# Gated linear attention beside a top-two expert layer: recurrence work regrouped around the table change, eight slots a step, norm rows ahead of the sort

## The chip, the cores and the metric

One core of one Trainium2 chip runs the kernel. The time is device microseconds of one execution. The kernel before has a median of 604.32 us over three runs (603.98 to 606.22); the profiled execution took 605.33 us, of which 603.0 us are the span from its first to its last instruction.

## The reference

The input is x of 32 x 256 tokens with 128 values each. The kernel treats it as 64 tiles of 128 tokens, in 16 blocks of four tiles.

```python
xn = layernorm(x)                                  # no weights
# attention branch: 16 heads, key size 4, value size 8
q, k = xn @ Wq, xn @ Wk * DK**-0.5
log_gate = log_sigmoid(xn @ Wg1 @ Wg2) / 16
v, gate = xn @ Wv, silu(xn @ Wg + bg)
state = state * exp(log_gate) + k v^T ; o = q state      # scan over 256 tokens
s = gate * headnorm(o) @ Wo
# expert branch: 8 experts, hidden 256
top-2 of xn @ router_w.T, softmax over the two
y = sum of weight_e * (gelu(xn @ w1[e]) @ w2[e]) over the two experts
out = x + s * silu(y)
```

## The kernel before

The program has one instruction list per engine, written out by hand; each engine runs its list in order, and semaphores tie the lists together. There is no planner: the order in which the calls stand is the order of execution.

**Start.** DVE takes statistics of all tiles (`stats_of`, `spread`), GpSimd makes `rstd`, DVE `shift`, ScalarE writes normalised rows (`normal`), TensorE turns them (`turn_x`, into two PSUM banks in turn), ScalarE and DVE split the turned block into a high and a low half (`keep_turned`, `low`), and TensorE makes router logits (`logits`). For each of four groups of 16 tiles, DVE finds the two experts of every token (`top_two`) and its place in a list sorted by pair of experts (`places`), with a count from TensorE (`count_group`). GpSimd then sends every row to its place in device memory with one indirect DMA per tile (`send`, 64 of them). `tile_table` and `slot_table` work out which experts each of the 91 slots of 128 sorted tokens has; the DMA queue stores padding rows and, when all sends have landed, begins to load slots. There are ten slot buffers (`RING`): the load of slot u+10 waits until the result of slot u has been sent back.

**Steps.** The main part has `STEPS` = 18 steps of eight places, e = 0 to 7. `units(k, e, ahead)` says which expert slot has its turn at a place; slots begin in step 3 and with `UNITS` = 7 the last place of a step has none. At the place of slot u TensorE does `up(u)` and `down(u-1)`, ScalarE `gelu(u)` and `weigh_first(u-1)`, DVE `add_second(u-1)`. Pairs of slots are turned three places ahead of the first of the pair (`turn_slots`, the first thing in a place), and GpSimd sends a result back four places behind (`send_back`, the first thing in a place of its list).

Among these stands the recurrence of the attention branch. In step k, TensorE makes the projections of block k+1 (`project`, places `PROJ_SLOTS`), the decay sums of block k (`decay`, place 6), the state products of block k-1 (`past_sums`, `cross`, and `states` in places `STATE_SLOTS`, one PSUM bank), and the output products of block k-2 (`wo`, place 6). At place 6 ScalarE copies the `wo` product (L520) and then runs `exponentials`: it loads the table set with Exp and Ln by name (L446), and makes `o_ln`, `kg_neg`, `e_neg`, `e_pos`, `span_dec`, `o_r` and `kg_neg` again. The set for gelu or tanh comes back by an automatic load at the next function that needs it. `key_decay`, `query_decay` and `outer` need the exponentials; they run on DVE for the first `LENT` = 3 blocks and on GpSimd after.

**End.** When all results have landed, the DMA queue loads them back by block (`load_back`, `BACK` = 4 buffers), `gate_back` multiplies (even blocks DVE, odd GpSimd), `add_back` adds to x, and `store` writes. `last_pass` says at which place each block does this: from place 4 of step 16 on, two blocks a place, and block 15 at the very end.

## Time and profile before

| | |
|---|---|
| median of three runs | 604.32 us |
| profiled execution, its span | 605.33 us, 603.0 us |
| TensorE matmul, weight load busy | 67%, 46% |
| DVE, ScalarE, GpSimd busy | 59%, 48%, 47% |
| mean granted TensorE clock | 0.90 of 2.4 GHz |
| chain that ended last: TensorE, issue, GpSimd, DVE, ScalarE | 40%, 22%, 15%, 12%, 5% |

Busy shares are averages over a start (to about 164 us), thirteen steps with expert slots and a tail (from about 553 us). A bracket behind a row of a timeline gives how long its engine had stood idle and what released it. A table load appears as ACT_TABLE_LOAD at the line of the call that needs it.

### The profile page before, as it was taken

How to read it: one execution, taken by the hardware profiler on the slowest of the kernel's cores; microseconds unless marked ns; L12 is line 12 of the kernel's file. 1: busy time of each engine (PE TensorE's matmuls, PEld its weight loads, DVE VectorE, ACT ScalarE, POOL GpSimd, SP SyncE). 2: the span in 40 equal slices, each digit the busy share in tenths (PEclk: the TensorE clock that was granted, in tenths of full speed). 3: DMA queues.
4: the chain of work that ended last, by engine and by line, in shares of the span. 5: the costliest groups of instructions: out<-in, count | busy, mean ns of one | idle time of the engine just before them, and what ended most of it. 6: DMA issues, size and time to landing. Idle time of an engine off the chain costs nothing.

```text
span 603.0 us, 11641 instructions
## 1 busy us (share of the span) xinstructions
PE 402.8 (67%) x3037; PEld 279.2 (46%) x3037; DVE 355.3 (59%) x817; ACT 291.6 (48%) x612; POOL 281.8 (47%) x309
## 2 busy tenths in 40 slices
PE   0143435266697979797979797979797979786320
PEld 0033212122465656565656565656565656574110
DVE  7857365765575656555555555656555556573772
ACT  0454328225447473747374637463747374734200
POOL 5505777770004444444445444545454445455441
PEclk9999999996899989889998999999889999897655
DMA  5941111232100111111111111111101111100494
GB/s 164 268 126 35 52 55 49 65 109 60 36 3 28 36 33 32 32 31 34 34 28 32 32 38 29 31 32 36 32 28 37 32 32 33 34 23 15 144 281 143
DMA packets 49854, 35.77 MB, mean 59 GB/s; under 512 B 6730, under 2 KB 45267, under 8 KB 49795
## 3 DMA queue, kind: packets, MB, share of 16 engines
q1 hardware_dynamic: 44834, 24.77, 14.8%
q0 software_dynamic: 4960, 10.27, 5.4%
q8 instruction: 31, 0.51, 0.3%
q14 instruction: 29, 0.23, 0.1%
HBM read 16.87 MB, written 18.14 MB: 58 GB/s over the span
## 4 chain that ended last, share of the span: by engine, by line
PE 40%; issue 22%; POOL 15%; DVE 12%; ACT 5%; DMA 3%; SPq 1%; POOLq 0%; DVEq 0%; ACTq 0%
PE state_ps L975 10%; PE y_ps L1042 8%; POOL mixed L396 7%; POOL kv L289 2%; PE h_ps L1032 2%; DMA back<-mixed 2%; POOL q_dec L300 2%; PE misc_ps L918 2%; ACT row L424 2%; PE h_ps L1033 2%; PE h_ps L1034 2%; PE misc_ps L919 2%; PE misc_ps L920 2%; PE misc_ps L999 2%; DVE stats L582 2%
## 5 line engine op out<-in xcount | busy, mean ns | idle before, releaser
L396 POOL DMA_INDIRECT mixed<-silu,slot x91 | 92.8, 1020 | 195.8 <-DVE silu L835 183.8
L1042 PE MATMUL y_ps<-w_sb,h_act 128*128 x728 | 101.5, 283 | 0.1
L826 DVE SCALAR_TENSOR_TENSOR mix<-y_ps,slot,ya 128x128 f32<-128x128 f32 x91 | 31.9, 351 | 103.5 <-ACT ya L480 103.5
L1042 PEld LDWEIGHTS y_ps<-w_sb,h_act 128*128 128x128 f32 x728 | 89.7, 194 | 0.5 <-issue 0.2
L975 PE MATMUL state_ps<-kv,tri 128*128 128x512 f32 x128 | 81.0, 719 | 11.5 <-issue 6.2
L382 POOL DMA_INDIRECT slots<-row,place_u x64 | 65.8, 1027 | 38.6 <-DVE place_u L705 20.0
L443 ACT ACTIVATE proj<-misc_ps 128x448 f32<-128x448 f32 x64 | 34.8, 543 | 91.9 <-PE misc_ps L954 91.5
L475 ACT ACTIVATE h_act<-h_ps 128x512 f32<-128x512 f32 x91 | 54.3, 597 | 45.2 <-PE h_ps L1034 44.6
L1032 PE MATMUL h_ps<-slot_t,w_hi 128*128 128x128 f16 x364 | 71.0, 227 | 0.8 <-issue 0.8
L1033 PE MATMUL h_ps<-slot_t,w_hi 128*128 128x128 f16 x364 | 70.6, 226 | 0.0
L1034 PE MATMUL h_ps<-slot_t,w_lo 128*128 128x128 f16 x364 | 70.3, 226 | 0.0
L770 DVE TENSOR_TENSOR qs<-state_ps,q_dec 128x512 f32<-128x512 f32 x64 | 44.2, 691 | 43.1 <-PE state_ps L975 32.1
L289 POOL TENSOR_TENSOR kv<-k_dec,proj 128x512 f32<-128x512 f32 x52 | 56.2, 1081 | 1.8
L999 PE MATMUL misc_ps<-proj,k_dec 128*64 128x128 f32 x64 | 10.3, 408 | 69.2 <-POOL q_dec L300 56.9
L480 ACT ACTIVATE ya<-y_ps,slot 128x128 f32<-128x128 f32 x91 | 33.5, 368 | 28.9 <-PE y_ps L1042 28.9
L778 DVE TENSOR_REDUCE o<-qs 128x128 f32<-128x512 f32 x64 | 43.9, 686 | 2.2
L1032 PEld LDWEIGHTS h_ps<-slot_t,w_hi 128*128 x364 | 37.0, 102 | 7.1 <-issue 4.3
L1033 PEld LDWEIGHTS h_ps<-slot_t,w_hi 128*128 x364 | 37.0, 102 | 5.4 <-issue 4.6
L999 PEld LDWEIGHTS misc_ps<-proj,k_dec 128*64 128x64 f32 x64 | 4.8, 187 | 71.5 <-issue 71.5
L1034 PEld LDWEIGHTS h_ps<-slot_t,w_lo 128*128 x364 | 37.1, 102 | 0.1
L424 ACT ACTIVATE row<-xs,shift,rstd 128x128 f32<-128x128 f32 x64 | 26.1, 482 | 18.1 <-DVE shift L604 18.1
L975 PEld LDWEIGHTS state_ps<-kv,tri 128*128 128x128 f32 x128 | 24.7, 227 | 19.1 <-issue 14.5
(217 smaller groups left out, 836.2 us busy)
## 6 DMA issues: line engine op xcount, KB each, us to landing
slot<-slots SPq DMA_DIRECT2D x91, 65.5 KB, 1.8
xs<-in_L_attn_inputs_dram SPq DMA_DIRECT2D x32, 128.0 KB, 2.6
back<-mixed SPq DMA_DIRECT2D x16, 256.0 KB, 3.4
out_dram<-xs SPq DMA_DIRECT2D x32, 128.0 KB, 2.8
slots<-pad SPq DMA_DIRECT2D x55, 65.5 KB, 2.2
mixed<-silu,slot POOLq DMA_INDIRECT x91, 2.3
w_raw<-in_L_ffn_w_dram SPq DMA_DIRECT2D x1, 1024.0 KB, 8.2
w_sb<-in_L_ffn_w_dram SPq DMA_DIRECT2D x2, 512.0 KB, 9.1
```

What stands on the lines that cost most here:

```text
L289: eng.tensor_tensor(kv[i][:, :].rearrange("p (h v k) -> p h v k", h=HEADS, v=DV), kk, vv, ALU.mult).then_inc(kv_done, 1)
L382: pool.indirect_dma_start(slots[:, :], bass.IndirectOffsetOnAxis(place_u[:, t:t + 1], 0), row[:, t, :], None).then_inc(sent[t // TILES], 16)
L396: pool.indirect_dma_start(mixed[:, :], bass.IndirectOffsetOnAxis(slot[u % RING][:, TOKEN:TOKEN + 1].bitcast(U32), 0), silu[u // 2 % (RING ...
L424: i = act.activation(row[:, t, 0:P], xs[:, t, :], ACT.Identity, bias=shift[:, t:t + 1], scale=rstd[:, t:t + 1])
L475: act.activation(h_act[u % 3][:, :], h_ps[u % 2][:, :], ACT.Gelu).then_inc(gelu_done, 1)
L770: dve.tensor_tensor(qs[i % 2][:, :].rearrange("p (h v k) -> p h v k", h=HEADS, v=DV), state_ps[:, :].rearrange("p (h v k) -> p h v k", h=H ...
L778: dve.tensor_reduce(o[:, i, :].rearrange("p (h v) -> p h v", h=HEADS), qs[i % 2][:, :].rearrange("p (h v k) -> p h v k", h=HEADS, v=DV), AX_X,
L975: pe.matmul(state_ps[:, :], tri[:, :], kv[i][:, :], start=True, stop=True).then_inc(state_done, 1)
L1032: pe.matmul(dst, w1_hi[f][:, w], xh, start=True, stop=False)
L1033: pe.matmul(dst, w1_hi[f][:, w], xl, start=False, stop=False)
L1034: m = pe.matmul(dst, w1_lo[f][:, w], xh, start=False, stop=True)
L1042: m = pe.matmul(y_ps[u % 2][:, i * P:(i + 1) * P], h_act[u % 3][:, (2 * i + f) * P:(2 * i + f + 1) * P], w2_sb[f][:, bass.ds(experts[u][i] ...
```

## The change

- `UNITS` goes from 7 to 8, so that every place has a slot and slots fill steps 3 to 14 (the last with three). `last_pass` starts at place 0 of step 16. `BACK` goes from 4 to 6, and all six first loads are issued ahead of the first store. `LENT` goes from 3 to 2.
- TensorE: `past_sums` goes from place 0 to 1, `cross` from 2 to 3, `decay` from 6 to 5; states from places 0, 2, 3, 4 to 1, 2, 3, 4; projections from 0, 1, 4, 5 to 1, 2, 4, 5. ScalarE's `turned_query` and DVE's `past_of` follow `past_sums`; the square of `o` and `head_var` go from place 6 to 5.
- `exponentials` makes `e_neg`, `e_pos` and `span_dec` first, and loads the gelu set by name at its end. `query_decay` comes before `outer(0)`.
- Start: four PSUM banks for turned blocks; ScalarE makes norm rows one block ahead; the sort of a group follows its four `low` calls; the projections of block 0, the w1 split and step 0 come after the logits or the table; the memset of `pad` on DVE goes from the front to between the statistics of groups 2 and 3, and GpSimd makes all `rstd` before it fills `pad`.

```diff
@@ -39,12 +39,12 @@
 RING = 10
 PADS = NC + RING + 4
 FIRST_STEP = 3
-LENT = 3
-UNITS = 7
+LENT = 2
+UNITS = 8
 GROUPS = 4
 GT = NT // GROUPS
 GB = GT // TILES
-BACK = 4
+BACK = 6
 
 
 def gla_moe_kernel(nc, x, Wq, Wk, Wg1, Wg2, Wv, Wg, bg, Wo, router_w, w1, w2, out):
@@ -72,7 +72,7 @@
         turn_ps = ps("turn_ps")
         state_ps = ps("state_ps")
         misc_ps = [ps(f"misc_ps{i}") for i in range(2)]
-        logit_ps, route_ps, xt_ps = (h_ps[0], y_ps[0]), h_ps[1], (turn_ps, state_ps)
+        logit_ps, route_ps, xt_ps = (h_ps[0], y_ps[0]), h_ps[1], (turn_ps, state_ps, y_ps[1], misc_ps[1])
 
 
         xs = sb("xs", [P, NT, P])
@@ -186,8 +186,8 @@
             [sem(f"back_loaded{i}") for i in range(BACK)], [sem(f"gated_back{i}") for i in range(BACK)], sem("summed"),
             sem("stored"))
 
-        PROJ_SLOTS = (0, 1, 4, 5)
-        STATE_SLOTS = (0, 2, 3, 4)
+        PROJ_SLOTS = (1, 2, 4, 5)
+        STATE_SLOTS = (1, 2, 3, 4)
         PAIRS_OF_SLOTS = (SLOTS + 1) // 2
         STEPS = blocks + 2
         CONSTS = 45
@@ -204,7 +204,7 @@
 
         def last_pass(step, e):
 
-            first = 8 * LAST_UNIT_STEP + UNITS + 5
+            first = 8 * LAST_UNIT_STEP + 16
             return [b for b in range(blocks) if max(first + b // 2, 8 * (b + 2) + 7) == 8 * step + e]
 
         def last_of_pair(v):
@@ -272,11 +272,12 @@
                     t = TILES * b + 2 * c
                     sp.dma_start(ob[b, c], xs[:, t:t + 2, :]).then_inc(stored, 16)
 
-            for b in range(blocks + BACK):
-                if b >= BACK:
-                    store(b - BACK)
-                if b < blocks:
-                    load_back(b)
+            for b in range(BACK):
+                load_back(b)
+            for b in range(blocks):
+                store(b)
+                if b + BACK < blocks:
+                    load_back(b + BACK)
             sp.wait_ge(stored, 16 * 2 * blocks)
 
         def outer(eng, b, i):
...
@@ -407,8 +408,8 @@
                         gate_out(pool, k - 1)
                     if LENT <= k < blocks and e == 6:
                         key_decay(pool, k)
+                        query_decay(pool, k)
                         outer(pool, k, 0)
-                        query_decay(pool, k)
                     if LENT <= k < blocks and e == 7:
                         outer(pool, k, 1)
                     for b in last_pass(k, e):
...
@@ -444,14 +445,6 @@
 
             def exponentials(m, b, n):
                 act.preload_act_table_set("natural_log_exp_and_others")
-                if m is not None:
-                    wait(act, o_ve_done, m + 1)
-                    wait(act, o_r_done, m)
-                    act.activation(o_ln[:, :], o_ve[:, :], ACT.Ln).then_inc(o_ln_done, 1)
-                if n is not None:
-                    wait(act, kg_neg_done, n + 1)
-                    wait(act, kg_ln_done, n)
-                    act.activation(kg_neg[:, :, :], kg_neg[:, :, :], ACT.Exp).then_inc(kg_exp_done, 1)
                 if b is not None:
                     wait(act, decay_done, b + 1)
                     wait(act, q_done, b)
@@ -461,13 +454,22 @@
                     act.activation(e_pos[:, :, :], dec, ACT.Exp, scale=1.0 / GATE_NORM).then_inc(e_done, 1)
                     act.activation(span_dec[:, :], misc_ps[0][:, TILES * KW:TILES * KW + 1], ACT.Exp,
                                    scale=1.0 / GATE_NORM).then_inc(e_done, 1)
+                if n is not None:
+                    wait(act, kg_neg_done, n + 1)
+                    wait(act, kg_ln_done, n)
+                    act.activation(kg_neg[:, :, :], kg_neg[:, :, :], ACT.Exp).then_inc(kg_exp_done, 1)
+                if m is not None:
+                    wait(act, o_ve_done, m + 1)
+                    wait(act, o_r_done, m)
+                    act.activation(o_ln[:, :], o_ve[:, :], ACT.Ln).then_inc(o_ln_done, 1)
+                if n is not None:
+                    wait(act, kg_exp_done, n + 1)
+                    act.activation(kg_neg[:, :, :], kg_neg[:, :, :], ACT.Ln, bias=1.0).then_inc(kg_ln_done, 1)
                 if m is not None:
                     wait(act, o_ln_done, m + 1)
                     wait(act, o_n_done, m)
                     act.activation(o_r[:, :], o_ln[:, :], ACT.Exp, scale=-0.5).then_inc(o_r_done, 1)
-                if n is not None:
-                    wait(act, kg_exp_done, n + 1)
-                    act.activation(kg_neg[:, :, :], kg_neg[:, :, :], ACT.Ln, bias=1.0).then_inc(kg_ln_done, 1)
+                act.preload_act_table_set("gelu_and_others")
 
             def gelu(u):
                 wait(act, up_done, u + 1)
...
-                    keep_turned(b - 1)
-                if b > GB and b % GB == 1 and b < blocks:
+            normal(0)
+            for b in range(blocks):
+                if b + 1 < blocks:
+                    normal(b + 1)
+                keep_turned(b)
+                if b > GB and b % GB == 1:
                     gap_tanh(b // GB - 1)
-                if 10 <= b < 14:
-                    copy_proj(0, b - 10)
-                if b == 14:
-                    for f in range(FH):
-                        wait(act, w1_loaded, 16)
-                        act.activation(w1_hi[f][:, :].rearrange("p (e n) -> p e n", n=P), w1_raw[:, :, f * P:(f + 1) * P],
-                                       ACT.Copy).then_inc(w1_high, 1)
-                if b == 15:
-                    exponentials(None, None, 0)
+            for f in range(FH):
+                act.wait_ge(w1_loaded, 16)
+                act.activation(w1_hi[f][:, :].rearrange("p (e n) -> p e n", n=P), w1_raw[:, :, f * P:(f + 1) * P],
+                               ACT.Copy).then_inc(w1_high, 1)
+            for i in range(TILES):
+                copy_proj(0, i)
+            gap_tanh(GROUPS - 1)
+            exponentials(None, None, 0)
             for k in range(STEPS):
                 step(k)
 
...
@@ -835,34 +834,31 @@
                 dve.scalar_tensor_tensor(out=silu[v % (RING // 2)][:, 0:n, :], in0=mix_t[v % 2][:, 0:n, :], scalar=1.0,
                                          in1=mix[v % 2][:, 0:n, :], op0=ALU.add, op1=ALU.mult).then_inc(silu_done, 1)
 
-            dve.memset(pad[:, :, :], 0.0).then_inc(pad_made, 1)
             for g in range(GROUPS):
                 for b in range(GB * g, GB * g + GB):
                     stats_of(b)
                 spread(g)
                 if g >= 1:
                     shift_of(g - 1)
-                else:
-                    split_small()
+                    if g == 1:
+                        split_small()
+                    if g == 2:
+                        dve.memset(pad[:, :, :], 0.0).then_inc(pad_made, 1)
             shift_of(GROUPS - 1)
             dve.wait_ge(tokens_made, 1)
             dve.tensor_copy(row[:, :, TOKEN:TOKEN + 1].bitcast(I32).rearrange("p t a -> p (t a)"),
                             token[:, :]).then_inc(tokens_kept, 1)
-            for b in range(blocks):
-                g = b // GB
-                low(b)
-                if b == 14:
+            for g in range(GROUPS):
+                for b in range(GB * g, GB * g + GB):
+                    low(b)
+                top_two(g)
+                if g == GROUPS - 1:
                     negative_abs(0)
-
-                if b % GB == 0 and g >= 1:
-                    top_two(g - 1)
-                    places(g - 1)
+                places(g)
+            slot_table()
             log_gate(0)
-            top_two(GROUPS - 1)
+            split_w1()
             negative_abs(1)
-            places(GROUPS - 1)
-            slot_table()
-            split_w1()
 
             for k in range(STEPS):
                 for e in range(8):
@@ -876,11 +872,11 @@
                         silu_of(u // 2)
                     if 1 <= k and k + 1 < blocks and e == 6:
                         negative_abs(k + 1)
-                    if 1 <= k <= blocks and e == 6:
+                    if 1 <= k <= blocks and e == 5:
                         head_var(k - 1)
                     if lent(k - 1) and e < 2:
                         outer(dve, k - 1, 2 + e)
-                    if 1 <= k <= blocks and e == 0:
+                    if 1 <= k <= blocks and e == 1:
                         past_of(k - 1)
                     if 1 <= k <= blocks and e in STATE_SLOTS:
                         i = STATE_SLOTS.index(e)
...
@@ -1058,14 +1054,12 @@
                         down(units(k, e, -1))
                     if units(k, e, 1) is not None:
                         read_experts(units(k, e, 1))
-                    if 1 <= k <= blocks and e == 0:
+                    if 1 <= k <= blocks and e == 1:
                         past_sums(k - 1)
-                    if 1 <= k <= blocks and e == 2:
+                    if 1 <= k <= blocks and e == 3:
                         cross(k - 1)
                     if 1 <= k <= blocks and e in STATE_SLOTS:
                         states(k - 1, STATE_SLOTS.index(e))
-                    if k < blocks and e == 6:
-                        decay(k)
                     if 2 <= k <= blocks + 1:
                         m = k - 2
                         if e == 2:
...
@@ -1092,22 +1086,31 @@
                             i.then_inc(wo_done, 1)
                     if k + 1 < blocks and e in PROJ_SLOTS:
                         project(k + 1, PROJ_SLOTS.index(e))
+                    if k < blocks and e == 5:
+                        decay(k)
 
             pe.wait_ge(split_done, 1)
-            for b in range(blocks + 1):
-                if b < blocks:
-                    turn_x(b)
-                    count_group(b // GB - 1)
-                if b == 9:
-                    pe.wait_ge(bias_ready, 32)
-                if 10 <= b < 14:
-                    project(0, b - 10)
-            step(0)
+            for g in range(GROUPS):
+                more = range(GB * (g + 1), min(GB * (g + 2), blocks))
+                for b in more[:1]:
+                    turn_x(b)
+                logits(GB * g + GB - 1)
+                for b in more[1:]:
+                    turn_x(b)
+                if g + 1 < GROUPS:
+                    count_group(g)
+                for b in more[:-1]:
+                    logits(b)
+            pe.wait_ge(bias_ready, 32)
+            for i in range(TILES):
+                project(0, i)
             count_group(GROUPS - 1)
             tile_table()
+            step(0)
             for k in range(1, STEPS):
                 step(k)
 
```

## Rows read from the trace of the kernel before

**Rows 1.** Busy time by stretch (stretch, us, busy of each engine, PEclk, DMA share, GB/s).
```profile
431.91:462.04 30.13, 25.30 (x199) 18.57 (x199) 16.96 (x34) 18.09 (x39) 14.47 (x14) 0.89 0.13 35
...
sum 270.87, PE 225.74 PEld 164.73 DVE 154.85 ACT 155.96 POOL 128.52; mean PE 25.08 PEld 18.30 DVE 17.21 ACT 17.33 POOL 14.28
```

**Rows 2.** TensorE's timeline of one step (start, us, engine, line, op, [idle before <-releaser]).
```profile
420.57 1.10 PE L975 MATMUL state_ps<-kv,tri 128*128 128x512 f32 x2 [0.43 <-issue]
...
424.80 0.44 PE L1015 MATMUL turn_ps<-ident,slot 128*128 128x128 f32 x2
...
425.08 0.22 PE L1032 MATMUL h_ps<-slot_t,w_hi 128*128 128x128 f16 x1
...
425.75 1.11 PE L1042 MATMUL y_ps<-w_sb,h_act 128*128 x8
...
426.69 0.60 PE L983 MATMUL misc_ps<-log_g,decay_sum 128*128 128x256 f32 x2
...
427.56 1.16 PE L1091 MATMUL misc_ps<-wo,go_t 128*128 128x128 f32 x8
...
435.01 0.69 PE L999 MATMUL misc_ps<-proj,k_dec 128*64 128x128 f32 x4 [4.39 <-POOL q_dec L300]
```

**Rows 3.** ScalarE's timeline around the same step's table change.
```profile
428.75 0.60 ACT L520 ACTIVATE row<-misc_ps 128x512 f32<-128x512 f32 x1 [0.97 <-PE misc_ps L1091]
...
429.37 1.28 ACT L446 ACT_TABLE_LOAD   x1
...
431.66 0.17 ACT L462 ACTIVATE span_dec<-misc_ps 128x1 f32<-128x1 f32 x1
...
432.55 1.28 ACT L487 ACT_TABLE_LOAD   x1
...
434.28 1.28 ACT L475 ACT_TABLE_LOAD   x1
```

**Rows 4.** GpSimd's timeline of the same step.
```profile
421.55 0.96 POOL L396 DMA_INDIRECT mixed<-silu,slot  x1 [5.49 <-DVE silu L835]
...
431.91 0.72 POOL L296 TENSOR_TENSOR k_dec<-proj,e_neg 128x256 f32<-128x256 f32 x1 [2.70 <-ACT span_dec L462]
...
435.07 1.01 POOL L396 DMA_INDIRECT mixed<-silu,slot  x1 [0.16 <-issue]
```

**Rows 5.** The DMA queue's slot loads, and the page's landing time of slots.
```profile
424.50 1.60 SPq L260 DMA_DIRECT2D slot<-slots  x2
...
slot<-slots SPq DMA_DIRECT2D x91, 65.5 KB, 1.8
```

**Rows 6.** Timelines of DVE, GpSimd, DMA queue and TensorE before step 3.
```profile
2.03 4.64 DVE L838 MEMSET pad<- 128x5502 f32 x1 [2.03 <-issue]
...
49.58 1.19 POOL L382 DMA_INDIRECT slots<-row,place_u  x1 [18.09 <-DVE place_u L705]
...
134.92 0.96 POOL L382 DMA_INDIRECT slots<-row,place_u  x1 [0.30 <-issue]
...
147.67 37.61 SPq L260 DMA_DIRECT2D slot<-slots  x12
...
121.92 0.69 PE L999 MATMUL misc_ps<-proj,k_dec 128*64 128x128 f32 x4 [5.08 <-issue]
...
141.75 0.70 PE L999 MATMUL misc_ps<-proj,k_dec 128*64 128x128 f32 x4 [3.95 <-issue]
...
154.31 0.44 PE L1015 MATMUL turn_ps<-ident,slot 128*128 128x128 f32 x2
...
164.51 0.70 PE L999 MATMUL misc_ps<-proj,k_dec 128*64 128x128 f32 x4 [3.26 <-DVE q_dec L300]
```

**Rows 7.** Timelines of TensorE and DVE in the tail.
```profile
552.61 0.70 PE L999 MATMUL misc_ps<-proj,k_dec 128*64 128x128 f32 x4 [5.19 <-POOL q_dec L300]
...
565.66 0.69 DVE L311 TENSOR_TENSOR back<-back,row 128x512 f32<-128x512 f32 x1 [1.31 <-DMA back<-mixed]
...
593.65 0.69 DVE L810 TENSOR_TENSOR xs<-xs,back 128x512 f32<-128x512 f32 x1 [1.17 <-POOL back L311]
```

More of the change, by code:

```diff
@@ L388, in _ @@
                       channel_multiplier=1).then_inc(pad_made, 1)
-            for g in range(GROUPS):
-                rstd_of(g)
             for g in range(GROUPS):
@@ L878, in _ @@
                         negative_abs(k + 1)
-                    if 1 <= k <= blocks and e == 6:
+                    if 1 <= k <= blocks and e == 5:
                         head_var(k - 1)
@@ L923, in turn_x @@
                 wait(pe, xn_done, b + 1)
-                wait(pe, xt_done, b - 1)
+                wait(pe, xt_done, b - 3)
                 for j in range(TILES):
-                    i = pe.transpose(xt_ps[b % 2][:, j * P:(j + 1) * P], row[:, TILES * b + j, 0:P], ident[:, :])
+                    i = pe.transpose(xt_ps[b % 4][:, j * P:(j + 1) * P], row[:, TILES * b + j, 0:P], ident[:, :])
                 i.then_inc(xt_turned, 1)
```

19 lines of the change are left out of this document (8 added, 11 removed).

## The prediction

> **What bounds the kernel now.** I read the table by step first, then TensorE's, ScalarE's, GpSimd's and the DMA queue's timelines of one step, then the start and the tail. Nine steps from 191.2 to 462.0 us take 270.87 us, 30.1 each, and TensorE is busy in 25.1 of them [rows 1]. The reader should see one hole per step: TensorE runs gapless through decay (426.69), `wo` (427.56) and the last expert work, then stands 4.39 us before `past_sums` (435.01), released by GpSimd's `q_dec` [rows 2]. That is the table change: `wo` result copied at 428.75, table load at 429.37, last exponential `span_dec` at 431.66 [rows 3], `k_dec` at 431.91 [rows 4]. After the hole the granted clock is 1.2 GHz for a while; it averages 0.89 of 2.4 GHz over this step [rows 1], so of 30.1 us about 2.3 are lost to it (22% of 30.13 us at half speed is 6.6 us; the part that is not idle loses half). So each step is a loop: TensorE to `wo`, ScalarE's tables, GpSimd, TensorE. DVE, ScalarE and GpSimd are busy for under two thirds of a step.
>
> **Units per step, 7 to 8.** The 91 expert slots take twelve steps instead of thirteen, and the empty eighth place goes. One unit costs TensorE 0.67 (`up`, 425.08 to 425.75), 0.94 (`down`, to 426.69) and half of a 0.28 us turn (424.80): 1.75 us [rows 2].
>
> **Places around the table change.** Take s as the start of the `wo` copy (428.75 in the row). The copy holds ScalarE 0.62 us. From the first load to the second are 3.18 us, of which 0.39 is a `ya` that no longer stands there, so 2.79; the second load takes 1.30, as the next activation follows 1.3 us after one starts [rows 3]. Gelu of the eighth unit then starts at s+4.71, lasts 0.6, and `down` of it can start at s+5.4. On TensorE `wo` starts at s-1.19; wo, turn, up, down, up (1.0+0.28+0.67+0.94+0.67) reach s+2.4. **Idle A: 3.0 us**, in place of 4.39: `past_sums` now stands behind this `down`, a place later, and `q_dec` is ready by then, so the old wait is gone. What is late next is this gelu.
>
> Then the hidden cost. With eight places full, the next instruction of TensorE after that `down` is the turn of slots 4 and 5 of the step. There are ten slot buffers, so slot 5 is loaded only after `send_back` of unit 3 of the step before has landed. That unit is sent in place 7 of GpSimd's queue, behind `k_dec`, `q_dec` and `kv` of place 6, though its data is ready long before. The three exponentials come first now, so `span_dec` ends at s+2.6 (it was s+3.1). From `k_dec` to the send behind it are 3.16 us (431.91 to 435.07), in the new order the same three operations [rows 4]: the send starts at s+5.85. From a send to the slot load it releases are 2.95 us (421.55 to 424.50), and the load lands in 1.8 [rows 4, 5]: s+10.6. TensorE has finished `down` at s+6.3. **Idle B: 4.3 us.** Now the seven-unit numbering leaves one or two more places between such a send and its turn; with eight there are two. The other three turns of a step have 1 to 9 us in hand by the same count (the turn in place 7 the least, where TensorE waits anyway).
>
> New step: 30.1 + 1.75 - 4.39 + 3.0 + 4.3 = 34.8; the 0.43 us before a state matmul [rows 2] goes, because `up` and `down` now stand between all four states. **34.4 us for eight units**, against 30.1 for seven: 4.30 us a unit in both. The clock loss is kept at 2.3; bounds 1.0 (the two idles are split by a `down`) and 3.5 (longer idle), so 33.1 to 35.6 a step.
>
> **Gelu table by name.** In every second step ScalarE now loads at 432.55 for a tanh and again at 434.28 for gelu [rows 3]. The named set serves both. The gain, 1.3 us in every second step, is already in idle A; before, it fell into TensorE's wait. All cost is in the step above. What the row shows: 1.28 us a load, the next activation right behind it [rows 3]. The Trainium skill ("ScalarE: Activation LUTs", "What ACT_TABLE_LOAD costs") counts a drain on top, about 2.66 us for every switch. By that rule the path to `k_dec` is 1.4 us longer in every step; the row, with `span_dec` 2.3 us after the load's start, decides against it.
>
> **`log_gate`, head variance, decay, cross, key/query order.** They lie beside expert work of 1.6 us a place and cost nothing; if DVE or ScalarE came late in places 4 or 5, `decay` would move, bound 0 to 0.5 us a step, taken 0. Block 2's products go from DVE to GpSimd, which is free from 137 us on: 0.
>
> **The start.** The sort no longer has projections between its parts. Four banks let TensorE and ScalarE run a group ahead, so the routing chain on DVE should end some 16 us earlier by my count of its instructions; but step 0's projections then follow it (about 8 us). The 4.64 us memset of `pad` leaves its covered place at 2.03 and lands on DVE between statistics [rows 6]: price 4.6, of which the banks give back 1.1. So the first send goes from 49.58 to 53.1. The 64 sends are a queue of fixed pace: the last starts at 134.92 + 3.5 - 1.3 (two short waits go) = 137.1. The first slot load follows at 140.1 instead of 147.67, where it now stands behind the pad stores [rows 6]; the second load lands at 143.0, and TensorE, ready at about 139, waits for it. First turn 143.0 against 154.31. From there `past_sums` of step 3 took 10.2 us (164.51) [rows 6]; now two gelus' worth stands before it (second load 1.3, gelu 0.6, down 0.9, less GpSimd's path 1.0): 12. **155.0 against 164.5.** Bounds 149 (sends no later) and 160 (routing chain as slow as now).
>
> **The tail.** Ten intervals from step 3 to step 13 have idle B; from 13 to 14 no pair is left to turn: 34.4 - 4.3 - 1.1 = 29. A step without units takes 19.8 us now (121.92 to 141.75) [rows 6]; with the leftovers of three units I take 20.3 for 14 to 15, and 17 for 15 to 16, which has no projections. That gives 155.0 + 344 + 29 + 20.3 + 17 = 565.3 for `past_sums` of the last block, which is at 552.61 now. From there the end is 50.4 us off: 13 to the first pass (565.66), 28 for sixteen passes (last add 593.65), 9 after it [rows 7]. Now all expert rows have landed by then, `first` is 128, and six back buffers are full, so passes run beside the last block's recurrence: DVE's 15 passes of 1.3 and 7.6 us of recurrence make about 26 to its `o_n`; go, turn, `wo`, gate and add 8; then 9: 43 (bounds 40 and 48). Span 608.3, with the 2.3 us around it 610.6; this execution was 1.0 above the median of the runs, so **610**.
>
> **Rivals.** (a) *Slots arrive in time*, the other side: idle B is absent, if the slot of the send lands before s+6.3 instead of s+10.6, which it must miss by 4.3 us. For it: in the trace of before TensorE hardly waits on a slot. Against: there the numbering has spare places. Then a step is 30.1 less about 1 of clock, 29.1, and the time 610 - 53 = 557. (b) *Clock given back*: both idles are there, but the granted clock falls for a shorter time than now as `down` lies between; 33.1 a step, 610 - 13 = 597. For it: the second idle follows work. Against: idle grows from 4.4 to 7.3 us a step. (c) *Another turn is late too*: the turn in place 5 has 1 us in hand; if sends lag by 2.5 us, each step loses 1.5: 625. (d) *A table switch holds ScalarE longer than its row* when `e_neg` comes straight behind it: if that costs as much as one more load (1.3 us [rows 3]), thirteen steps give 17 us, 627. This is how the Trainium skill's rule of a drain (the same page and section as above) would come out here; the trace bears it out so far in no load. (e) The sort's chain, not the sends, sets the start: 615.
>
> **Chances.** Forecast (600 to 620) 0.50; (a) 0.12; (b) 0.16; (c) 0.10; (d) 0.04; (e) 0.08. A difference under 0.5% (601.3 to 607.3) can't be told from none. Faster takes (a), most of (b) and a bit of the forecast: 0.30; same 0.17; slower 0.53. Range 590 to 622: it leaves out (a) and parts of (c) and (d).
>
> **What would show it.** Idle before `down` 3 us, released by gelu; idle before the turn of slots 4 us, released by the slot's DMA, ten times; step 34.4 us; one table load less in every second step; first turn near 143; passes beginning with the last `past_sums`. A slot wait near zero makes it wrong on the fast side.

## The result, and the profile after

The kernel after takes 623.83 us (median of four runs, 622.16 to 624.72); the kernel before took 604.67 us in the same comparison (603.98 to 606.22). The ratio is 1.033, with a 95% interval of 1.0298 to 1.0363: 19 us slower. The forecast was 610 us, with a range up to 622. The direction and the two waits came as written; the size was 13.8 us short, and the time lies 1.8 us outside the range. The profiled execution took 622.16 us, its span is 619.7, its mean granted clock 0.863 of 2.4 GHz (before 0.899).

The table by step comes first again: ten steps of the middle, from `past_sums` in step 4 to `past_sums` in step 14 (columns as in [rows 1]).

```profile
191.69:532.30 340.61, 283.86 (x2208) 214.72 (x2207) 168.97 (x358) 174.99 (x380) 145.63 (x148) 0.88 0.12 32
```

34.1 us a step for eight slots, where [rows 1] has 30.1 for seven. TensorE is idle for 5.7 us of it, and it is busy for 28.4 where [rows 1] has 25.1. The eighth slot costs 1.75 by [rows 2]; the other 1.6 us of busy time is the same work at a lower clock (0.88 against 0.92 for the kernel before, from 194.27 to 524.86).

What TensorE waits for, over the whole run (us in total, times, longest):

```profile
PE turn_ps L1011 <- DMA slot<-slots: 28.3, 13, 3.1
PE y_ps L1038 <- ACT h_act L477: 22.6, 12, 2.2
...
PE state_ps L971 <- DVE qs L769: 12.5, 8, 5.4
...
PE misc_ps L995 <- POOL q_dec L301: 9.0, 2, 4.7
```

The 4.4 us wait for `q_dec` of every step [rows 2] is left only in the two light steps at the end, which have few slots or none. In its place stand the two forecast waits: the last `down` of a step for gelu, and the turn of slots for the slot's DMA. Here is TensorE's timeline through one table change, against [rows 2]:

```profile
383.51 1.13 PE L1085 MATMUL misc_ps<-wo,go_t 128*128 128x128 f32 x8 [0.23 <-issue]
...
387.30 0.23 PE L1028 MATMUL h_ps<-slot_t,w_hi 128*128 128x128 f16 x1 [0.73 <-DVE slot_t L818]
...
390.25 1.15 PE L1038 MATMUL y_ps<-w_sb,h_act 128*128 x8 [1.92 <-ACT h_act L477]
392.03 0.30 PE L1011 MATMUL turn_ps<-ident,slot 128*128 128x128 f32 x1 [0.62 <-issue]
394.87 0.47 PE L1011 MATMUL turn_ps<-ident,slot 128*128 128x128 f32 x1 [2.54 <-DMA slot<-slots]
395.14 0.31 PE L1028 MATMUL h_ps<-slot_t,w_hi 128*128 128x128 f16 x1
...
396.42 2.02 PE L1038 MATMUL y_ps<-w_sb,h_act 128*128 x8
398.37 0.70 PE L995 MATMUL misc_ps<-proj,k_dec 128*64 128x128 f32 x4
```

Four idle pieces of 0.73, 1.92, 0.62 and 2.54 us. The first slot of the pair is there, the second is not. After the last wait a piece of `up` takes 0.31 us where it took 0.22, and `down` 2.02 where it took 1.1: the granted clock is at its lower level of 1.2 GHz (0.50 of full speed in the window from 395.14 to 398.37). `past_sums` stands behind all of this.

ScalarE and GpSimd in the same step, against [rows 3] and [rows 4]:

```profile
384.68 0.60 ACT L522 ACTIVATE row<-misc_ps 128x512 f32<-128x512 f32 x1 [0.99 <-PE misc_ps L1085]
385.30 1.28 ACT L447 ACT_TABLE_LOAD   x1
386.59 0.38 ACT L453 ACTIVATE e_neg<-misc_ps 128x256 f32<-128x256 f32 x1
...
387.14 0.18 ACT L455 ACTIVATE span_dec<-misc_ps 128x1 f32<-128x1 f32 x1
...
388.23 1.28 ACT L472 ACT_TABLE_LOAD   x1
389.53 0.60 ACT L477 ACTIVATE h_act<-h_ps 128x512 f32<-128x512 f32 x1
...
387.40 0.73 POOL L297 TENSOR_TENSOR k_dec<-proj,e_neg 128x256 f32<-128x256 f32 x1 [1.76 <-ACT span_dec L455]
...
389.99 1.01 POOL L397 DMA_INDIRECT mixed<-silu,slot  x1 [0.15 <-issue]
```

With s = 384.68, the start of the `wo` copy: the second load at s+3.6, gelu at s+4.9, the late send at s+5.3, its slot turned at s+10.2. The prediction had s+5.85 and s+10.6 for the last two.

### The profile page after: what moved, and what is told of

It is laid out like the page before. It is cut to its first block, busy times and chain, and to the rows that moved or that the text cites. A ratio compares the mean times of both kernels' runs of the same rounds, so it can differ in the third digit from the quotient of the medians.

```text
span 619.7 us, 11634 instructions
## 1 busy us (share of the span) xinstructions
PE 427.8 (69%) x3037; PEld 299.7 (48%) x3037; DVE 340.9 (55%) x810; ACT 283.5 (46%) x607; POOL 284.4 (46%) x316
## 4 chain that ended last, share of the span: by engine, by line
PE 33%; issue 24%; POOL 22%; DMA 9%; DVE 6%; SPq 3%; ACT 2%; POOLq 0%; DVEq 0%; ACTq 0%
POOL slots L383 10%; PE y_ps L1038 9%; PE state_ps L971 8%; POOL mixed L397 5%; DMA mixed<-silu,slot 4%; DMA slot<-slots 3%; POOL kv L290 3%; PE h_ps L1028 2%; PE h_ps L1029 2%; PE h_ps L1030 2%; PE turn_ps L1011 2%; POOL k_dec L297 1%; SPq L227 1%; DVE stats L581 1%; PE misc_ps L995 1%
## 5 line engine op out<-in xcount | busy, mean ns | idle before, releaser
L397 POOL DMA_INDIRECT mixed<-silu,slot x91 | 89.4, 982 | 198.0 <-DVE silu L834 186.0
L1038 PE MATMUL y_ps<-w_sb,h_act 128*128 x728 | 116.3, 309 | 22.6 <-ACT h_act L477 22.6
L1038 PEld LDWEIGHTS y_ps<-w_sb,h_act 128*128 128x128 f32 x728 | 101.7, 216 | 25.3 <-issue 24.4
L971 PE MATMUL state_ps<-kv,tri 128*128 128x512 f32 x128 | 79.4, 706 | 14.2 <-DVE qs L769 12.5
L1028 PE MATMUL h_ps<-slot_t,w_hi 128*128 128x128 f16 x364 | 74.8, 233 | 7.8 <-DVE slot_t L818 4.0
L1029 PE MATMUL h_ps<-slot_t,w_hi 128*128 128x128 f16 x364 | 74.3, 231 | 0.0
L1030 PE MATMUL h_ps<-slot_t,w_lo 128*128 128x128 f16 x364 | 74.3, 231 | 0.0
L290 POOL TENSOR_TENSOR kv<-k_dec,proj 128x512 f32<-128x512 f32 x56 | 62.7, 1125 | 0.6
L769 DVE TENSOR_TENSOR qs<-state_ps,q_dec 128x512 f32<-128x512 f32 x64 | 44.2, 690 | 24.6 <-PE state_ps L971 20.3
L816 DVE CAST slot_t<-turn_ps 128x256 f16<-128x256 f32 (+1 forms) x46 | 19.3, 419 | 59.4 <-PE h_ps L1030 55.5
L1011 PE MATMUL turn_ps<-ident,slot 128*128 128x128 f32 x91 | 24.7, 330 | 32.7 <-DMA slot<-slots 28.3
L1028 PEld LDWEIGHTS h_ps<-slot_t,w_hi 128*128 x364 | 37.4, 103 | 15.5 <-issue 12.6
L1029 PEld LDWEIGHTS h_ps<-slot_t,w_hi 128*128 x364 | 38.1, 105 | 4.0 <-issue 3.6
```

The costliest lines, as they stand in the source:

```text
L290: eng.tensor_tensor(kv[i][:, :].rearrange("p (h v k) -> p h v k", h=HEADS, v=DV), kk, vv, ALU.mult).then_inc(kv_done, 1)
L397: pool.indirect_dma_start(mixed[:, :], bass.IndirectOffsetOnAxis(slot[u % RING][:, TOKEN:TOKEN + 1].bitcast(U32), 0), silu[u // 2 % (RING ...
L769: dve.tensor_tensor(qs[i % 2][:, :].rearrange("p (h v k) -> p h v k", h=HEADS, v=DV), state_ps[:, :].rearrange("p (h v k) -> p h v k", h=H ...
L971: pe.matmul(state_ps[:, :], tri[:, :], kv[i][:, :], start=True, stop=True).then_inc(state_done, 1)
L1011: i = pe.transpose(turn_ps[:, u % 2 * P:(u % 2 + 1) * P], slot[u % RING][:, 0:P], ident[:, :])
L1028: pe.matmul(dst, w1_hi[f][:, w], xh, start=True, stop=False)
```

## The experiments

Each kernel is told by its edit. "After" and "before" are the two kernels compared above; each set ran beside before, whose median was 603.5 to 604.6 us in the four sets.

### First set: what is late, and through what

**Twelve slot buffers.** Five back buffers make room for them.

```diff
-RING = 10
+RING = 12
-BACK = 6
+BACK = 5
```

> The changed kernel with twelve slot buffers instead of ten (and five back buffers instead of six, for room). Theory (the turn in place 1 waits for a slot that hangs on a send stuck behind key_decay, query_decay and outer): slot 5 of a step then hangs on a send two places earlier, TensorE's wait on a slot goes (2.5 us of waiting ten times, plus some of the time at 1.2 GHz after it), a step falls from 34.5 to 30.5 to 31.5 us, the whole to 580 to 592. Rival (the eighth unit and the gelu behind the table change are what a step costs, the slot wait only fills a time that another wait would fill): step stays above 33.5, 615 to 624.

585.25 us, ratio to before 0.968 (0.963 to 0.973): 38.6 us less than after. Ten steps:

```profile
190.49:497.51 307.02, 271.82 (x2208) 208.30 (x2208) 169.86 (x358) 174.66 (x381) 148.62 (x151) 0.93 0.13 35
```

30.7 us a step instead of 34.1: idle 3.5 instead of 5.7, and 1.2 us less busy time for the same 2208 matmuls at 0.93 of the clock. The wait for gelu stays (27.7 us in all, 12 times). So the slot wait is real, it comes through the ring of buffers, and each microsecond of idle time that went took about half a microsecond of busy time with it (1.2 for 2.2).

**The late send earlier.** GpSimd sends the result of place 7 back in place 6, ahead of `key_decay`.

```diff
-                    if u is not None:
+                    if u is not None and not (e == 7 and k < blocks and k >= FIRST_STEP):
+                        send_back(u)
+                    u = units(k, e, -3)
+                    if u is not None and e == 6 and FIRST_STEP <= k < blocks:
                         send_back(u)
```

> The changed kernel; GpSimd issues the send of place 7 at the end of place 6's send, ahead of key_decay. Theory: the send starts some 4 us earlier, the slot lands before TensorE has finished the down behind the table change, the wait goes as with twelve buffers: 582 to 595. If the DMA round trip from send to slot (2.95 + 1.8 us) alone were too long, whatever stands before it, the gain would be small: above 612.

597.53 us, ratio 0.988 (0.983 to 0.993); 26 us less than after, 2.5 above the expected range. The slot waits are down to 7.2 us (4 times, 4.3 of it at the very first slot). So it was this one send. But the kernel is 12 us slower than with twelve buffers, and a step is 32.2 us. The send itself does not hold up `k_dec`, which follows the start of `span_dec` by 0.26 us as in after (279.01 after 278.75 here, 387.40 after 387.14 there). TensorE stands idle for 0.6 us more in a step than with twelve buffers, in pieces of 0.4 to 0.8 us before `past_sums` or `cross` that no view puts down to a releaser, and is busy for 0.9 us more. Why is open; the profiled execution was the longest of the four (602.2 us).

**Seven slots a step.** After with `UNITS = 7`, and the passes at `8 * LAST_UNIT_STEP + UNITS + 5`.

> The changed kernel with seven units a step (the last pass at its old place), everything else as changed. Theory (eight units make the ring tight, and that alone makes it slower; the regrouping shortens the idle time from 4.4 to 3.0 us): no slot wait, thirteen steps of about 28.7 us, start 156, so 572 to 590. Rival (the regrouping itself costs, for example because gelu waits behind the table change): steps of 30 or more, 598 or slower.

582.2 us, ratio 0.962 (0.956 to 0.967). A step is 29.6 us. Slot waits are 11.5 us over the run, 3.8 of them at the first pair of slots and 7.7 later. The empty eighth place was not waste.

**The gelu table by name, in the kernel before.**

```diff
+                act.preload_act_table_set("gelu_and_others")
```

at the end of `exponentials`.

> The kernel before with one line more: the gelu set is loaded by name at the end of the exponentials. One table load less in every second step. As TensorE waits for q_dec there and not for gelu, 602 to 605; if the third load were on the path, 6 x 1.3 us less: 597.

599.74 us, ratio 0.994 (0.992 to 0.996): a small gain where none was expected. The expectation was that the third load falls into TensorE's wait anyway. It does, yet the wait itself became 0.3 us shorter (56.9 to 52.6 us over thirteen steps). In before GpSimd's end of the path, and beside it DVE:

```profile
432.71 1.07 POOL L289 TENSOR_TENSOR kv<-k_dec,proj 128x512 f32<-128x512 f32 x1
433.74 1.17 POOL L300 TENSOR_TENSOR q_dec<-proj,e_pos 128x256 f32<-128x256 f32 x1
...
432.83 1.49 DVE L800 TENSOR_TENSOR o_n<-o,o_r 128x512 f32<-128x512 f32 x1
```

and with the table named:

```profile
428.09 1.07 POOL L289 TENSOR_TENSOR kv<-k_dec,proj 128x512 f32<-128x512 f32 x1
429.11 0.72 POOL L300 TENSOR_TENSOR q_dec<-proj,e_pos 128x256 f32<-128x256 f32 x1
...
429.63 0.75 DVE L801 TENSOR_TENSOR o_n<-o,o_r 128x512 f32<-128x512 f32 x1
```

`q_dec` takes 1.17 us where `o_n` runs beside its first 0.6 us and 0.72 where `o_n` comes at its end; `o_n` takes 1.49 beside `kv` and 0.75 where it meets the last 0.2 us of `q_dec` (the rows are those of every second step; means over eight steps: `q_dec` 1038 and 725 ns, `o_n` 1350 and 720). In before, `o_n` starts behind `kv` and ends 0.5 us after it (433.78, 434.32), and `q_dec` ends 0.6 us after `o_n`: as if one after the other. With the table named, `o_n` again ends 0.55 us after GpSimd's instruction (429.83, 430.38). The named load keeps ScalarE from `ya` for 1.4 us more, DVE gets to `o_n` later, and it meets `q_dec` at its end or not at all. By the Trainium skill ("SBUF — State Buffer", "SBUF: two separate sides"), VectorE and GpSimd take turns at one pair of ports and the loser waits for the whole instruction. The rows agree. That naming the table has this effect through timing, and not otherwise, is read from the two traces and was not tested apart.

### Second set: the start, the tail, and a control

**Before with twelve buffers** (`RING = 12` alone).

> The kernel before with twelve slot buffers instead of ten, nothing else. Theory: ten buffers delay TensorE only where a send in place 7 meets a turn in the first place of the next step, and the numbering of seven units leaves a place more there; TensorE's list of waits of before holds no wait on a slot. So no change: 603.5 us, 602 to 605. Rival: more buffers shorten every step (fewer collisions of loads and sends), also here: 590 us or less.

602.63 us, ratio 0.997 (0.995 to 1.000). As the theory has it: in before, which waits for no slot, more buffers change nothing.

**The passes from step 15 on**, in after: `first = 8 * LAST_UNIT_STEP + 8`.

> The kernel after with first = 8 * LAST_UNIT_STEP + 8: the sixteen passes begin in step 15 instead of step 16, while TensorE has no expert work. In the trace of after all expert rows are back at 546 us, step 15 runs from 554 to 573 and the tail from the last block's past_sums takes 46.2 us, with DVE's passes waiting for GpSimd's gate products (4 to 5 us each). Theory (passes and recurrence share the step and its waits are filled by the other): step 15 longer by 8, tail shorter by 14, so 617 us, 613 to 621. Rival (DVE's and GpSimd's work is the bound, wherever it stands): 623 to 626.

624.55 us (ratio 1.032, 1.026 to 1.037): the theory fell, the rival held. The step from the next-to-last to the last `past_sums` grew from 19.6 to 29.7 us and the tail shrank from 46.2 to 37.6, so what the passes gain at the end they take from the recurrence ahead of it.

**The memset of `pad` in front again**, in after.

> The kernel after with the memset of pad back in front of the statistics on DVE. Theory: the 4.6 us of the memset stand on DVE's path to the first send; undone, the first send starts at 50 instead of 53 us, all 64 sends follow at their pace, and so does the first slot load: 620.8 us, 619 to 623, with past_sums of step 3 at 153 instead of 156.0. Rival (TensorE at the projections and the table is as late as the slots): 623.8 us.

615.24 us, 8.6 less than after where 3 were expected (ratio 1.020, 1.014 to 1.025). GpSimd's first send, first in after, then with the memset in front:

```profile
54.02 1.19 POOL L383 DMA_INDIRECT slots<-row,place_u  x1 [16.58 <-DVE place_u L704]
```

```profile
48.26 1.19 POOL L383 DMA_INDIRECT slots<-row,place_u  x1 [16.58 <-DVE place_u L704]
```

5.8 us earlier. In after the memset's row (25.58, 4.64 us) has 1.09 us of DVE standing idle right before it, with no releaser, which the other order doesn't have at this place: 5.73 together. 5.4 of the 5.8 reach the first slot load (141.47 to 136.07), and 4.6 `past_sums` of step 3 (156.03 to 151.45). The spans differ by 7.9: the other 3.3 lie in the steps, and no run explains them. Half of it is one light step (21.7 against 20.0), where the granted clock was 0.81 in after and 1.00 here; with the passes later it was 1.00 too, and there the memset had its new place.

**Twelve buffers, memset in front, passes from step 15.**

> The kernel after with twelve slot buffers (and five back buffers), the passes from step 15 on and the memset in front. If the three parts add up: 585.3 us (twelve buffers alone) less 6 for the tail less 3 for the start, 576 us, 572 to 581. Rival: the start's gain is lost, since with twelve buffers the first slots wait for something else: 579.

579.3 us without the longest of the four executions (584.97), 580.5 with it; ratio 0.957 (0.948 to 0.966): within the expected range, nearer the rival's 579; the passes gave nothing here either.

### Third set: what else holds a step

**The copy of `wo` last.** ScalarE's copy of the `wo` product moves behind `exponentials`; with twelve buffers and the memset in front.

```diff
                     if e == 6 and k <= blocks:
                         exponentials(...)
+                    if 2 <= k <= blocks + 1 and e == 6:
+                        m = k - 2
+                        wait(act, wo_done, m + 1)
+                        wait(act, sent[m], 16 * TILES)
+                        act.activation(row[...], misc_ps[1][...], ACT.Copy).then_inc(attn_done, 1)
```

(and the same lines are gone ahead of it).

> The kernel after with twelve slot buffers, the memset in front, and ScalarE's copy of the wo product moved behind the exponentials and the second table load. Twelve buffers alone gave 585.3 us, the memset in front 8.6 less; so 577 without the last part. The copy waits 1.0 us for wo and lasts 0.6, and both table loads stand behind it; behind the exponentials it delays only the next gelu by its 0.6. Theory (what is left of a step's hole, 2.3 us of wait for gelu, hangs on ScalarE's path): gelu 1.0 us earlier in each of 12 steps, 565 us, 560 to 570. Rival (another wait, a state product or k_dec, takes its place): 574 to 579.

556.25 us, ratio 0.922 (0.916 to 0.927): 4 us better than the expected range. ScalarE's load no longer waits for `wo`:

```profile
372.88 0.37 ACT L482 ACTIVATE ya<-y_ps,slot 128x128 f32<-128x128 f32 x1 [0.35 <-PE y_ps L1038]
373.27 1.28 ACT L447 ACT_TABLE_LOAD   x1
...
377.50 0.60 ACT L531 ACTIVATE row<-misc_ps 128x512 f32<-128x512 f32 x1
377.99 0.59 ACT L477 ACTIVATE h_act<-h_ps 128x512 f32<-128x512 f32 x1
```

and the ten steps:

```profile
178.36:471.33 292.97, 264.51 (x2207) 200.82 (x2208) 170.17 (x358) 173.41 (x381) 149.41 (x151) 0.97 0.14 37
```

29.3 us a step, 1.4 less than with twelve buffers alone: 0.7 of it is idle time, 0.7 the clock (0.97 instead of 0.93). I had counted only the first, and had left out the two light steps (36.7 us together instead of 40.0).

**The same alone**, in after with its ten buffers.

> The kernel after with ScalarE's copy of the wo product behind the exponentials, nothing else; still ten buffers. Theory: the path ScalarE, k_dec, q_dec, kv, send, slot load, turn of slots begins 1.6 us earlier against wo, and it alone sets the length of a step with ten buffers: 1.6 us in each of ten steps, 608 us, 604 to 613. Rival (the wait for gelu and the wait for the slot are separate, only the first shrinks and the second grows by as much as TensorE is early): the slot wait stays, 620 to 624.

597.9 us, ratio 0.990 (0.987 to 0.993): 26 us less than after, and 6 below the expected range. The ten intervals are 32.8 us instead of 34.5, so 17 us; 3 more in the two light steps, 1.4 in the step ahead of them, 2.6 in the start. TensorE still waits 25.8 us for slots. The theory's mechanism holds (a path from ScalarE to the slot load that moves as a whole), at 1.7 us a step; what I missed is that the steps without slots hang on the same path.

**The old places, with twelve buffers.** `past_sums`, `cross`, the states and the projections go back to their places of before.

```diff
-        PROJ_SLOTS = (1, 2, 4, 5)
-        STATE_SLOTS = (1, 2, 3, 4)
+        PROJ_SLOTS = (0, 1, 4, 5)
+        STATE_SLOTS = (0, 2, 3, 4)
...
-                    if 1 <= k <= blocks and e == 1:
+                    if 1 <= k <= blocks and e == 0:
                         past_sums(k - 1)
-                    if 1 <= k <= blocks and e == 3:
+                    if 1 <= k <= blocks and e == 2:
                         cross(k - 1)
```

(`turned_query` and `past_of` likewise.)

> The kernel after with twelve slot buffers and with past_sums, cross, the states and the projections back in the places of before (0; 2; 0, 2, 3, 4; 0, 1, 4, 5); decay and the head variance stay in place 5. Theory: with a slot in every place, a down that waits for gelu stands ahead of past_sums in place 0 too, and q_dec is ready at about that time; so the moves of the recurrence are worth little by themselves: 587 us, 584 to 592 (twelve buffers alone 585.3). Rival (the moves carry the shorter hole): TensorE waits 2 us or more for q_dec in each step again, 605 to 615.

584.35 us, ratio 0.967 (0.961 to 0.973): the same as the 585.25 of the new places.

**Seven slots, twelve buffers, memset in front, copy last.**

> As the one with twelve buffers, memset in front and copy last, but with seven slots a step in place of eight (passes from the place that this numbering gives). The kernel after with seven slots took 582.2 us with 7.7 us of waits for slots left. Less 8.6 for the memset, 5 for the slot waits, 6 for the copy: 563 us, 558 to 570. If eight slots a step are worth something once no slot is late, this one is slower than the one with eight; by the first runs (29.6 us for seven, 30.8 for eight) they should be within 5 us of each other.

551.66 us (550.09 to 553.79), ratio 0.914 (0.907 to 0.920): the fastest kernel of this study, 52 us below before, and better than the range. Eleven steps of 27.7 us:

```profile
176.28:480.81 304.53, 273.61 (x2202) 201.66 (x2202) 186.28 (x371) 179.05 (x391) 153.26 (x154) 0.94 0.13 35
```

### Fourth set: was it the eighth slot or the places?

**The passes later** (`first = 8 * LAST_UNIT_STEP + 20`), in after.

> The kernel after with the passes from place 4 of step 16 on (first = 8 * LAST_UNIT_STEP + 20), as they stood before the change. In the trace of after DVE stands 4.34 us in step 16 in front of past_of, in an add that waits for a GpSimd product which GpSimd makes behind kv and go. Theory: the early passes delay the last block's recurrence by these 4 us and gain as much at the end: 622 us, 619 to 626 (after 623.8). Rival (they cost 3 us or more, which is the tail's share of the miss): 618 or less.

621.25 us (618.45 to 624.18), ratio 1.029 (1.025 to 1.033). The tail in its trace is 43.7 us instead of 46.2, but the medians' intervals overlap with those of after: a difference of 2.5 us, seen in one trace, not told apart by the times. The rival's 618 or less was not reached.

**Before with the copy last.**

> The kernel before with ScalarE's copy of the wo product behind the exponentials, nothing else. Theory: in before too the path ScalarE, k_dec, q_dec to past_sums sets the hole of 4.4 us in each step; it begins 1.6 us earlier, so thirteen steps are 1.6 us shorter: 582 us, 577 to 590. Rival (ScalarE's late copy delays the gelu or tanh that follows by as much): 600 to 604.

578.23 us, ratio 0.956 (0.950 to 0.962), 25.5 us less with one instruction moved. TensorE's wait for `q_dec` fell from 56.9 to 39.1 us over 13 steps, 1.4 a step; a step is 28.4 instead of 30.1.

**The old places, with the ten buffers of after.**

> The kernel after, with its ten slot buffers, and past_sums, cross, states and projections in the places of before. With twelve buffers these moves were worth nothing (584.4 against 585.3 us). Theory: the step with ten buffers is set by the path from the wo copy over k_dec and the send to the slot load, which the moves don't touch: 624 us, 620 to 628. Rival (with a slot wait in the step the place of past_sums matters): off by 6 us or more on either side.

605.6 us, ratio 1.001 (0.999 to 1.004): 18 us less than after. My theory said no change, and it fell. The slot wait is gone from this kernel's steps (5.3 us in all, 4.3 of it at the first slot), with the same ring, the same queue of sends and eight slots. Its timeline shows what stands there:

```profile
383.52 1.57 PE L1038 MATMUL y_ps<-w_sb,h_act 128*128 x8 [2.05 <-ACT h_act L477]
385.30 0.69 PE L995 MATMUL misc_ps<-proj,k_dec 128*64 128x128 f32 x4 [0.20 <-issue]
385.92 0.48 PE L997 MATMUL misc_ps<-ident,q_dec 128*128 128x128 f32 x1
386.19 1.68 PE L971 MATMUL state_ps<-kv,tri 128*128 128x512 f32 x2
387.71 0.35 PE L914 MATMUL misc_ps<-wall_hi,xt 128*128 128x448 f16 x1
...
388.53 0.44 PE L1011 MATMUL turn_ps<-ident,slot 128*128 128x128 f32 x2
```

Between the `down` that waits for gelu and the turn of the late slot stand 3.2 us of recurrence (385.30 to 388.53). The turn comes 5.0 us after the start of that `down`; in after it comes at once behind it, and its second slot is turned 4.6 us after. The change took exactly this cover away and put it behind the wait. With twelve buffers there is nothing to cover, so there the places are worth nothing. The cover does not hide all that ten buffers cost: with the same old places and twelve buffers the kernel took 584.35 us, 21 less. Its ten steps took 312.7 us against 327.8 here, with TensorE idle for 4.1 us a step against 4.7 and busy for 27.2 against 28.0. The extra idle time stands in pieces of up to 0.7 us that no view puts down to a releaser, and no run explains it.

**Before with eight slots** (`UNITS = 8` alone).

> The kernel before with eight slots a step instead of seven, nothing else (ten slot buffers, old places, old order of the exponentials, loads of tables as they come). Theory: the full numbering alone makes the slot wait, so steps of 35 us from past_sums of step 3 (164.5) on: ten of them, then 31, 21.7 and 19.6, and a tail of 45: 634 us, 627 to 642, with waits of TensorE for slots near 30 us. Rival (the wait comes from the new places of the change, not from the count): no slot waits, 595 or less.

618.59 us (618.52 to 623.64), ratio 1.026 (1.021 to 1.031). Both theories fell: no slot waits (0.5 us in all), and yet slower. The steps are 33.0 us for eight slots, 4.13 a slot instead of 4.30, so the steps with slots gain. But the recurrence needs its steps for 16 blocks in any case, and now two of them run with next to no slots: the last two intervals are 26.6 and 18.3 us. From step 3 on, `past_sums` of the last block comes 406.7 us later (161.70 to 568.40), and 388.1 in before (164.51 to 552.61).

## Why the prediction was wrong in size, and what it had right

| term | predicted | trace of after | |
|---|---|---|---|
| `past_sums` of step 3 | 155.0 | 156.03 | +1.0 |
| ten intervals with a slot wait | 344 | 345.2 | +1.2 |
| step 13 to 14 | 29 | 31.1 | +2.1 |
| 14 to 15, 15 to 16 | 20.3, 17 | 21.7, 19.6 | +3.9 |
| tail | 43 | 46.2 | +3.2 |
| span | 608.3 | 619.7 | +11.4 |
| median less span | 1.3 | 4.1 | +2.8 |

The last `past_sums` rows of after, from which the terms come:

```profile
532.30 0.44 PE L995 MATMUL misc_ps<-proj,k_dec 128*64 128x128 f32 x4
...
553.98 0.69 PE L995 MATMUL misc_ps<-proj,k_dec 128*64 128x128 f32 x4 [4.25 <-POOL q_dec L301]
...
573.53 0.69 PE L995 MATMUL misc_ps<-proj,k_dec 128*64 128x128 f32 x4 [4.70 <-POOL q_dec L301]
```

- **The start** was right within 1.4 us at each station: first send 54.0 (53.1), last send 138.4 (137.1), first slot load 141.5 (140.1), first turn 143.5 (143.0). The memset is the one edit that a run shows to cost there, and it cost more than its share: 4.6 less 1.1 given back was the count, the undoing moved the first send by 5.8, of which 1.1 is the idle time right before the memset.
- **The step** was right in its sum and wrong in two terms that cancel. Idle A: 2.65 (0.73 and 1.92), 3.0 predicted. Idle B: 3.16 (0.62 and 2.54), 4.3 predicted. The path was right within half a microsecond (the turn at s+10.2 for s+10.6), but TensorE is not ready at s+6.3: the `down` starts at s+5.6, and behind it come 0.6 us without a releaser and the turn of the first slot. The send came at s+5.3 and not at s+5.85, because the 3.16 us from `k_dec` to the send [rows 4] were read in a step where `q_dec` took 1.17 us beside `o_n` (433.74); after the change it takes 0.72, and `k_dec` to the send 2.6. The clock was kept at a loss of 2.3 us; TensorE's busy time grew by 1.6 more than the slot, so about 3.9, beyond my bound of 3.5.
- **The step that failed** is the end of the sum, "20.3 for 14 to 15, and 17 for 15 to 16", with the 29 for 13 to 14 ahead of it: together they were 6.0 us short. The windows of the two light steps (columns as in [rows 1]):

```profile
532.30:553.98 21.68, 14.82 (x83) 9.03 (x82) 11.05 (x22) 10.43 (x24) 9.15 (x11) 0.81 0.29 89
553.98:573.53 19.55, 11.25 (x37) 5.56 (x38) 10.85 (x17) 6.92 (x13) 7.63 (x8) 0.67 0.02 6
```

  The 17 rested on the absence of projections, as if TensorE's work set this step. It doesn't: TensorE is busy for 11.3 of 19.6 us and waits 4.70 for `q_dec`. The step took 19.9 us in four other traces with the copy in its old place (twelve buffers, the send earlier, the memset in front, the passes later), 18.2 with the copy last alone and 17.4 with twelve buffers and the memset in front besides. So it hangs on ScalarE's path, which I had priced for the steps with slots only. The 20.3 was near: in four traces with the same instructions there (twelve buffers, without and with the other two edits of the second set, the memset in front, the passes later) it was 20.0 us at a clock of 0.97 to 1.00. In after, with the same waits of 0.93 and 1.68 us ahead, the clock fell at `decay` (1.22 us instead of 0.70) and stayed low in `wo` (2.07 instead of 1.16), which stand ahead of ScalarE's path; why in this execution and not in those is open. In the 29, idle B went out at 4.3 us, but it measured 3.16.
- **The tail** was given 43 us: 26 of DVE's own work up to `o_n`, then 8 and 9, with no wait of DVE in between. They measured 28.6 (`o_n` at 602.10), 8.3 and 9.3. DVE stands idle before the row that follows; `past_of` and the next state wait behind it, since the GpSimd product it needs is made behind `kv` and `go`:

```profile
579.80 1.54 DVE L809 TENSOR_TENSOR xs<-xs,back 128x512 f32<-128x512 f32 x1 [4.34 <-POOL back L312]
```

- **Attribution.** The prediction blamed the eighth slot for idle B and called the moves around it neutral or good. The runs say that it takes both: eight slots in the old places show no slot wait in their steps (618.6 us in before, 605.6 in after), and seven slots in the new places 7.7 us of it over the run (582.2). With eight slots and ten buffers the moved places cost 18 us, since they uncovered a wait; the eighth slot costs more, 42 us in the new places and 15 in before. The forecast came out near because it followed the new order of instructions as it stands, not because it knew what the order was worth.
- **Rivals.** (a), slots in time, did not happen: the slot is 2.5 us late. Its price was too high as well: with twelve buffers, which take the wait away, the step was 30.7 us and not 29.1, the kernel 585 and not 557. (b) is refuted by the clock, (c) by the waits (one in each of ten steps at the forecast turn, 2.2 to 3.1 us, and a single one of 0.69 us at another), (d) by [rows 3] and its counterpart after: `e_neg` begins 1.29 us after the load's start, with nothing on top. The Trainium skill ("ScalarE: Activation LUTs", "What ACT_TABLE_LOAD costs") counts a drain there, which this trace does not show. (e) is refuted by the sends, which followed one another at their pace up to the first slot load (138.4, 141.5). Named table: predicted at nothing on its own; in before it gave 0.6%, by a collision on DVE and GpSimd that no step of mine had.
- **Outside the span.** 2.8 us of the miss lie in none of these steps: the profiled execution was 1.0 us above the median before, which the forecast took off again, and 1.7 below it after. The four runs of after spread over 2.6. Without the 2.8 the time would have been 621.0 us, just inside the range.

## What to carry to other kernels

Before an instruction is moved, list what stands between the latest wait and the next one on that engine. The moved work may be the cover of a wait that no view shows, because it is covered; the kernel before had no wait on slots at all. And where a step hangs on a path over several engines, look at what stands at its head: a copy of 0.6 us whose result nothing needs before the next `past_sums`, queued with a 1.0 us wait ahead of a table load, was worth 25 us here, more than the whole change cost. Filling every place is no gain in itself if another chain fixes the number of steps.

## What the runs showed of the hardware

- Idle time went along with a lower granted clock. In the steps with eight slots TensorE's busy time for the same work was 28.4 us at a mean grant of 0.88 (after), 27.2 at 0.93 (twelve buffers) and 26.5 at 0.97 (copy last besides), with idle times of 5.7, 3.5 and 2.8. Between these kernels a microsecond of idle time less took 0.5 to 1.1 us of busy time with it.
- The same instructions with the same waits can meet a different clock: one light step took 21.7 us at 0.81 in after and 20.0 at 1.00 in the kernel with the memset in front.
- Two instructions of DVE and GpSimd that both read from SBUF can stretch each other: `q_dec` 0.72 or 1.17 us, `o_n` 0.75 or 1.49.
- A scatter from GpSimd to the load that may follow it: here the late send starts at 389.99 and the slot it frees is turned at 394.87, 4.9 us later, and no compute engine works on it meanwhile.
